# A mixture of experts whose norm, routing and row transfers run in eight batches, with a region of fixed room for each expert

**Profiler page.** The page is one execution under the profiler, slowest core; times in us unless marked ns, Lnnn a source line. Parts: engine busy times, 40 slices in busy tenths (PEclk is TensorE's granted clock), DMA queues, the critical chain, the costliest instruction groups (busy, mean ns, idle before and its releaser), DMA issues.

```text
span 2144.0 us, 65325 instructions
## 1 busy us (share of the span) xinstructions
PE 1688.6 (79%) x21901; PEld 1435.9 (67%) x21965; DVE 1482.0 (69%) x3807; ACT 1309.0 (61%) x4126; POOL 1493.2 (70%) x2112
## 2 busy tenths in 40 slices
PE   3888888799999667999997999989000199999990
PEld 3777777688888554666665788876000199999990
DVE  3666666588887895888885888877400087777776
ACT  3777777566665686888885777756111266666650
POOL 7999999577776676888885666648388655555550
PEclk9999999999999997999999999995555599999995
DMA  9500000000000004666764000000011111111118
GB/s 303 111 2 2 2 2 2 10 17 19 17 18 12 1 2 128 211 205 208 208 202 113 19 20 19 20 8 1 19 52 51 48 48 49 50 50 51 49 44 239
DMA packets 116212, 141.15 MB, mean 66 GB/s; under 512 B 14449, under 2 KB 90802, under 8 KB 115634
## 3 DMA queue, kind: packets, MB, share of 16 engines
q1 hardware_dynamic: 107442, 119.39, 19.8%
q0 software_dynamic: 8448, 17.58, 2.5%
HBM read 72.39 MB, written 64.54 MB: 64 GB/s over the span
## 4 chain that ended last, share of the span: by engine, by line
PE 38%; POOL 10%; DVE 7%; issue 3%; DMA 2%; ACT 1%; SPq 0%; POOLq 0%; DVEq 0%; ACTq 0%
PE bank L1098 11%; POOL sorted_rows L571 6%; PE bank L1106 6%; PE bank L1237 5%; PE bank L1251 5%; DVE arena L997 3%; POOL arena L537 3%; PE bank L1194 2%; PE bank L1153 2%; DVE mx L1002 2%; PE bank L1297 2%; PE bank L1135 1%; PE bank L1269 1%; DMA arena<-y_tok 1%; PE bank L1167 1%
## 5 line engine op out<-in xcount | busy, mean ns | idle before, releaser
L695 ACT ACTIVATE arena<-bank 128x512 f32<-128x512 f32 x384 | 230.5, 600 | 193.6 <-PE bank L1237 193.3
L1251 PE MATMUL bank<-v,arena 128*64 128x64 f32 x8192 | 294.9, 225 | 0.0
L1251 PEld LDWEIGHTS bank<-v,arena 128*64 128x64 f32 x8192 | 259.6, 138 | 39.1 <-issue 31.0
L1098 PE MATMUL bank<-xn,arena 128*128 128x128 f32 x2176 | 268.1, 277 | 0.6 <-ACT arena L745 0.6
L1237 PE MATMUL bank<-w_sb,arena 128*128 128x128 f32 x1536 | 244.9, 282 | 24.7 <-POOL arena L537 19.3
L543 POOL TENSOR_TENSOR root<-ss,half 128x20 f32<-128x20 f32 x64 | 262.4, 4100 | 0.0
L1098 PEld LDWEIGHTS bank<-xn,arena 128*128 128x128 f32 x2176 | 256.5, 194 | 0.9 <-issue 0.9
L1237 PEld LDWEIGHTS bank<-w_sb,arena 128*128 128x128 f32 x1536 | 165.6, 142 | 99.9 <-POOL arena L537 47.9
L665 ACT COPY v<-bank 64x64 f32<-64x64 f32 x1024 | 216.7, 212 | 20.1
L563 POOL TENSOR_TENSOR held<-half 128x1 f32<-128x1 f32 x200 | 89.2, 446 | 187.0 <-DVE o_sb L889 136.6
L438 POOL TENSOR_TENSOR arena<-kT,headmask_sb 128x512 f32<-128x512 f32 x192 | 200.2, 1043 | 10.7 <-ACT kT L649 5.8
(11 more groups left out here) (175 smaller groups left out, 4521.1 us busy)
## 6 DMA issues: line engine op xcount, KB each, us to landing
pos_dram<-arena SPq DMA_DIRECT2D x64, 512.0 KB, 3.0
arena<-pos_dram SPq DMA_DIRECT2D x128, 256.0 KB, 4.2
sorted_rows<-arena SPq DMA_DIRECT2D x4, 2244.0 KB, 25.4
arena<-sorted_rows SPq DMA_DIRECT2D x136, 66.0 KB, 1.8
ctx_sb<-in_ctx_in SPq DMA_DIRECT2D x128, 64.0 KB, 1.8
arena<-y_tok SPq DMA_DIRECT2D x32, 256.0 KB, 4.2
w_sb<-in_w SPq DMA_DIRECT2D x3, 2048.0 KB, 14.6
out<-x_sb SPq DMA_DIRECT2D x16, 256.0 KB, 3.9
```

The source lines that it names most:

```text
L695: act.activation(pT[:, k % 2, half * HALF:(half + 1) * HALF], bank[:, 7, :], ACT.Exp, scale=SCALE).then_inc(s["pT_out"], 1)
L1098: mm = pe.matmul(bank[:, 1 + 2 * (k % 2) + n, c * P:(c + 1) * P], w_now[:, k % 2, n, c * P:(c + 1) * P], rows_T[:, k, :], start=True, stop ...
L1251: mm = pe.matmul(half_rows(pv_ps, b)[:, g * PVW:g * PVW + PVN], pT[:, k % 2, g * P + b * S:g * P + (b + 1) * S], v2[:, k, b * PVB + g * PV ...
```

**Starting point.**

| | before |
|---|---|
| time, median of 3 | 2143.18 us (2140.93 to 2145.07) |
| the profiled execution: time, span | 2145.96 us, 2144.0 us |
| PE, DVE, ACT, POOL busy | 1688.6, 1482.0, 1309.0, 1493.2 us |
| chain that ended last | PE 38%, POOL 10%, DVE 7% of the span |
| `sorted_rows` L571 on that chain | 6% of the span |
| fill of `sorted_rows` | 4 transfers of 2244.0 KB, 25.4 us to land |

**Computes.**

```python
x = x + attention_0(layernorm(x)); x = x + cross_attention_0(layernorm(x), ctx)
x = x + gated_ffn_0(layernorm(x))
x = x + attention_1(layernorm(x)); x = x + cross_attention_1(layernorm(x), ctx)
xt = layernorm(x)                                   # 8192 x 128
logits = xt @ Wr + br                               # 8192 x 8
pr, idx = top_k(logits, 2);  w = softmax(pr)
cw = einsum('tk,tke->te', w, one_hot(idx, 8))
for e in range(8):
    h = silu(xt @ W1[e] + b1[e]) * (xt @ W2[e] + b2[e])   # 128 -> 512
    y = y + (h @ W3[e] + b3[e]) * cw[:, e:e+1]            # 512 -> 128
x = x + y
```

**Change tried.** The room of `sorted_rows` grows from 136 to 520 tiles: expert e owns the 64 tiles from 64 e on, so a row's place doesn't depend on the counts of other experts. Norm, routing and row transfers go in eight batches of eight tiles. The normed rows are written to `x_all` by VectorE itself. A running count of each expert's rows (`cum16`) goes from batch to batch, and TensorE adds it into the ranks. The list of the 136 tiles, now with the tile of `sorted_rows` that each one reads, is made after the last batch; SP reads that tile's number before each load. The fill is five larger transfers. VectorE works out a row's way back with two operations in place of one. The core of the diff:

```diff
+BATCH = 8
+FILLS = 5
...
+    batches = tiles // BATCH
+    room = E * tiles + E
...
-        sorted_rows = nc.dram_tensor("sorted_rows", [etiles * P, RW], F32, kind="Internal").ap()
+        sorted_rows = nc.dram_tensor("sorted_rows", [room * P, RW], F32, kind="Internal").ap()
...
-            for k in range(SLOTS):
-                sp.dma_start(sorted_rows.rearrange("(t k p) d -> k p t d", p=P, k=SLOTS)[k],
-                             pad_rows[:, k, :].unsqueeze(1).broadcast_to([P, etiles // SLOTS, RW])).then_inc(rows_zero, 16)
+            blocks = room // SLOTS // FILLS
+            fill = sorted_rows.rearrange("(t p j) d -> p t (j d)", p=P, j=SLOTS)
+            for n in range(FILLS):
+                sp.dma_start(fill[:, n * blocks:(n + 1) * blocks, :],
+                             pad_rows[:, :, :].rearrange("p j d -> p (j d)").unsqueeze(1).broadcast_to([P, blocks, SLOTS * RW])).then_inc(rows_zero, 16)
...
+                sp.reg_load(tile_at[k], row_tile[0:1, bass.ds(t, 1)])
                 at_least(sp, s["row_xpose"], t - 3)
                 at_least(sp, s["y_dest"], t - 3)
-                sp.dma_start(rows_in[:, k, :], sorted_rows[bass.ds(t * P, P), :]).then_inc(row_ld[k], 16)
+                sp.dma_start(rows_in[:, k, :], sorted_rows[bass.ds(sp.snap(tile_at[k], min_val=0, max_val=room - 1) * P, P), :]).then_inc(row_ld[k], 16)
...
+            sp.wait_ge(s["assigned"], 2)
...
+                def powers(n):
+                    at = slice(n * BATCH, (n + 1) * BATCH)
+                    pool.wait_ge(s["stats"], (n + 1) * BATCH)
+                    pool.tensor_tensor(veps_all[:, at], mv_all[:, at, 1], eps[:, 0:1].broadcast_to([P, BATCH]), ALU.add).then_inc(s["rstd_self"], 1)
+                    pool.wait_ge(s["rstd_self"], n + 1)
+                    pool.tensor_tensor(rstd_all[:, at], veps_all[:, at], half[:, 0:1].broadcast_to([P, BATCH]), ALU.pow).then_inc(s["rstd"], 1)
...
+                    pool.wait_ge(s["placed"], t // BATCH + 1)
...
-                    pipeline(pool, [(norm_power, L["ln"])], tiles)
-                    pool.wait_ge(rows_zero, 16 * SLOTS)
-                    pool.wait_ge(s["placed"], 1)
-                    pipeline(pool, [(spread_out, 0)], tiles)
+                    for n in range(3):
+                        powers(n)
+                    pool.wait_ge(rows_zero, 16 * FILLS)
+                    for n in range(batches):
+                        for t in range(n * BATCH, (n + 1) * BATCH):
+                            spread_out(t, t % SLOTS, t // SLOTS)
+                        if n + 3 < batches:
+                            powers(n + 3)
...
-                def keep_rows(t, k, q):
-                    act.wait_ge(s["xn"], t + 1)
-                    act.copy(x_all[:, bass.ds(t * P, P)], xn[:, k, :]).then_inc(s["kept"], 1)
...
-                    act.wait_ge(s["kept"], tiles)
+                    act.wait_ge(s["xn"], t + 1)
...
-                    pipeline(act, [(keep_rows, L["f1"]), (moe_x_out, L["f1"])], tiles)
-                    act.wait_ge(s["route"], ROUTE_DEN)
+                    for n in range(batches + 1):
+                        if n < batches:
+                            for t in range(n * BATCH, (n + 1) * BATCH):
+                                moe_x_out(t, t % SLOTS, t // SLOTS)
+                        if n:
+                            for t in range((n - 1) * BATCH, n * BATCH):
+                                row_out(t, t % SLOTS, t // SLOTS)
+                    act.wait_ge(s["chosen"], batches)
                     act.activation(top[:, 4, :], top[:, 5, :], ACT.Exp).then_inc(s["second"], 1)
-                    act.wait_ge(s["placed"], 1)
-                    pipeline(act, [(row_out, 0)], tiles)
+                    act.wait_ge(s["assigned"], 2)
...
+            def stats(n):
+                for t in range(n * BATCH, (n + 1) * BATCH):
+                    dve.wait_ge(resid_sem(subs["m"]), subs["m"].base + t + 1)
+                    dve.bn_stats(st[:, t % SLOTS, :], tile_of(t)).then_inc(s["stats_self"], 1)
+                    dve.wait_ge(s["stats_self"], t + 1)
+                    dve.bn_aggr(mv_all[:, t, :], st[:, t % SLOTS, :]).then_inc(s["stats"], 1)
+
+            def normalize(n):
+                dve.wait_ge(s["rstd"], n + 1)
+                dve.wait_ge(s["stats"], (n + 1) * BATCH)
+                for t in range(n * BATCH, (n + 1) * BATCH):
+                    dve.tensor_scalar(x_all[:, t * P:(t + 1) * P], tile_of(t), mv_all[:, t, 0:1], rstd_all[:, t:t + 1], ALU.subtract, ALU.mult)\
+                       .then_inc(s["xn"], 1)
...
+            def route_batch(n):
+                of = slice(n * BATCH, (n + 1) * BATCH)
+                by_tile = lambda b: bank[:, b, 0:BATCH * E].rearrange("p (t e) -> p t e", e=E)
+                dve.wait_ge(s["logits"], (n + 1) * BATCH)
+                then(dve.tensor_tensor(lg, by_tile(1 + n % 2), br_sb[:, :].unsqueeze(1).broadcast_to([P, BATCH, E]), ALU.add))
+                pick(lg, m1, hot)
+
+                then(dve.scalar_tensor_tensor(l2, hot, -1.0e30, lg, ALU.mult, ALU.add))
+                pick(l2, m2, hot2)
+                then(dve.tensor_tensor(den[:, of], m2, m1, ALU.subtract))
+                dve.tensor_tensor(chosen[:, of, :], hot, hot2, ALU.add).then_inc(s["chosen"], 1)
+                dve.wait_ge(s["chosen"], n + 1)
+                then(dve.tensor_reduce(tally[:, 0, :], chosen[:, of, :].rearrange("p t e -> p e t"), AX.X, ALU.add))
+                then(dve.tensor_tensor(cum16[:, n + 1, :], cum16[:, n, :], tally[:, 0, :], ALU.add))
+
+                dve.wait_ge(s["counted"], n + 1)
+                then(dve.tensor_tensor(at, by_tile(3 + 3 * (n % 2)), region, ALU.add))
+                for c, one_hot in enumerate((hot, hot2)):
+                    then(dve.tensor_tensor(one_hot, one_hot, at, ALU.mult))
+                    then(dve.tensor_reduce(first, one_hot, AX.X, ALU.add))
+                    if c:
+                        dve.tensor_copy(place[:, of, c], first).then_inc(s["placed"], 1)
+                        dve.wait_ge(s["placed"], n + 1)
+                    else:
+                        then(dve.tensor_copy(place[:, of, c], first))
+
+            stats(0)
+            stats(1)
+            normalize(0)
+            for n in range(batches):
+                if n + 2 < batches:
+                    stats(n + 2)
+                if n + 1 < batches:
+                    normalize(n + 1)
+                route_batch(n)
+
+            dve.wait_ge(s["second"], 1)
             then(dve.tensor_scalar(den, w2c, 1.0, None, ALU.add))
...
+            dve.wait_ge(s["summed"], 1)
+            then(dve.tensor_copy(tally[:, 1, :], bank[:, 5, 0:E]))
...
+            dve.tensor_copy(expert_of[:, :], expert_f[:, :]).then_inc(s["assigned"], 1)
+            then(dve.tensor_tensor(upto, upto, left[0:1, :].unsqueeze(1).broadcast_to([1, etiles, E]), ALU.mult))
+            then(dve.tensor_reduce(row_tile_f[:, :], upto, AX.X, ALU.add))
+            then(dve.tensor_tensor(row_tile_f[:, :], row_tile_f[:, :], etile_no[:, :], ALU.add))
+            dve.tensor_copy(row_tile[:, :], row_tile_f[:, :]).then_inc(s["assigned"], 1)
...
-                dve.tensor_copy(y_to[:, n:n + 1], rows_in[:, k, P:P + 1]).then_inc(s["y_dest"], 1)
+                dve.tensor_scalar(y_pad[:, n:n + 1], rows_in[:, k, P:P + 1], float(TOP * tiles * P), float(k * P), ALU.is_ge, ALU.mult).then_inc(s["y_pad"], 1)
+                dve.wait_ge(s["y_pad"], t + 1)
+                dve.tensor_tensor(y_to[:, n:n + 1], y_pad[:, n:n + 1], rows_in[:, k, P:P + 1], ALU.add).then_inc(s["y_dest"], 1)
...
+                def moe_xpose(t):
+                    pe.wait_ge(s["xn"], t + 1)
+                    at_least(pe, s["xT"], t - 1)
+                    pe.transpose(bank[:, 4 * (t % 2), 0:P], x_all[:, t * P:(t + 1) * P], ident).then_inc(s["xpose"], 1)
+
+                def router(t):
+                    pe.wait_ge(s["xT"], t + 1)
+                    at_least(pe, s["placed"], t // BATCH - 1)
+                    at = t % BATCH * E
+                    pe.matmul(bank[:, 1 + t // BATCH % 2, at:at + E], xT[:, t % SLOTS, :], wr_sb[:, :], start=True, stop=True).then_inc(s["logits"], 1)
+
+                def count(n):
+
+
+                    pe.wait_ge(s["chosen"], n + 1)
+                    ranks = bank[:, 3 + 3 * (n % 2), 0:BATCH * E]
+                    first = n * BATCH
+                    pe.matmul(ranks, before16[:, :], chosen[:, first:first + BATCH, :].rearrange("p t e -> p (t e)"), start=True, stop=False,
+                              skip_group_check=True)
+                    for j in range(BATCH - 1):
+                        pe.matmul(ranks[:, (j + 1) * E:].rearrange("p (t e) -> p t e", e=E), ones16[:, :],
+                                  chosen[:, first + j, :].unsqueeze(1).broadcast_to([P, BATCH - 1 - j, E]), start=False, stop=False, skip_group_check=True)
```

(126 more changed lines are left out.)

**After the run.** Run time went down by 2.7%.

The changed kernel takes 2085.38 us (median of 4 runs, 2084.55 to 2085.86) beside 2144.12 us for the kernel before on the same chip: a ratio of 0.9726, 95% interval 0.9709 to 0.9742, 58.7 us off. The forecast was 2112 us, 2096 to 2129.

What follows compares the result with a forecast made beforehand. The handoff between engines was to bound the batches (period 25 us), TensorE the experts: 1470 + 7 x 25 + 23 is 1668, loads at about 1673 instead of 1703, 30 us off, so 2112 us, 8 in 10 between 2096 and 2129.

Steps and rivals of the forecast that it cites:

- the routing of seven batches hides under the transfers: Between last attention layer and experts: norm, transposes, router and routing chain of seven batches run under GpSimd's row transfers.
- the transfers keep their pace: GpSimd's row transfers before the experts stay as they are: 64 tiles x 2.64 = 169 us.
- the larger fill at the start, and one more VectorE step per expert tile, are free: The fill lies at the start under work without transfers; VectorE's extra step per expert tile fits its idle time.
- The first transfer at 1470 us: After batch 0 passes norm, transposes and routers, GpSimd's first row transfer comes at about 1470 us instead of 1533.
- 0.9 us per tile for transpose and router: Pace put for statistics, normalising, transposes and routers of two batches before the first transfer; also 7 us for eight tiles.
- A period of 25 us: Batch to batch: 13 us to last row copy, 7 for eight tiles, 4 to 5 for ranks and places; transfers take 21.
- rows down at about 1650 us with GpSimd alone as the bound: End of the row transfers if only GpSimd bounds them, at about 1650 us; the prediction did not expect that much.
- the tile list would end 5 us after the rows: Before the experts: the list waits behind the last row copies, ending a little after the rows (1668); loads at about 1673.
- the forecast 1673 us: Start of the experts' loads, put at about 1673 us instead of 1703.
- The forecast's way to a slower kernel: Four-engine handoffs cost each batch 5 us more; 30 us periods and a late tile list give about 2150 us; slower 0.04.

**Why the forecast had the direction right and half the size.**

The cause of the 58.7 us is the overlap. Before, GpSimd issued no row transfer until all 64 tiles were routed, at 1533.58 us; with regions of fixed room a row's place depends only on the tiles ahead of it, so the transfers start when eight tiles are routed, at 1461.94 us, and the routing of the other 56 runs beside them. With every new form kept and only the overlap taken out, the kernel took 2145.2 us, as long as before (ratio 1.0007, 0.9997 to 1.0016); from the start of the mixture to its first transfer it needed 90.6 us, the kernel before 91.5.

- That the routing of seven batches hides under the transfers, and that the transfers keep their pace: right. 128 of them took 124.7 us of GpSimd before and 126.3 after, and the tiles still follow each other every 2.64 us.
- That the larger fill at the start, and one more VectorE step per expert tile, are free: nothing speaks against it. The fill grew from 4 transfers of 2244 KB to 5 of 6864 KB, and the mixture begins at 1441.17 us instead of 1442.07. The kernels of the experiments, with the same fill, begin it between 1441.55 and 1444.42, so a cost of 1 or 2 us would not be seen; no run takes the fill alone. From the experts' first matmul on, the changed kernel takes 434.9 us and the kernel before 436.4.
- The first transfer at 1470 us: 8 us too late, it was issued at 1461.94. The term was mis-sized, for about half of it by 0.9 us per tile for transpose and router: two batches of eight tiles took 10.4 us where 14.4 were put. The 0.9 us was the pace of the old code. There each transpose went to one PSUM bank and waited for ScalarE to copy the tile before out of it, and each router matmul went to another single bank and waited for VectorE to do the same. The new code alternates between two banks for the transposes and leaves the logits of a whole batch in their bank, and the tiles follow every 0.63 us:

```profile
1475.45 0.45 PE L1344 MATMUL bank<-w_sb,arena 128*128 128x128 f32 x1
...
1476.71 0.45 PE L1344 MATMUL bank<-w_sb,arena 128*128 128x128 f32 x1
```

  These are the transposes of every second tile, 1.26 us apart, on TensorE at a granted clock of 0.5 (the lower of its two levels, 1.2 GHz) in both kernels. Which of the two single banks held the old pace is not shown: in the old trace the next transpose starts 0.15 us after ScalarE's copy ends, the next router matmul 0.14 us after VectorE's, and no run takes one away alone. The Trainium skill ("Perfetto Trace Analysis", Matmuls) states that independent groups of matmuls should rotate through different PSUM banks, so that the evacuation of one overlaps the next. This trace agrees, 0.63 us per tile beside 0.9, without telling the two banks apart.
- A period of 25 us, set by the handoff from ScalarE (a batch's row copies, then transposed copies) through TensorE (routers, ranks) to VectorE (the next batch's places): this step failed, and with it the largest part of the forecast (7 x 25 + 23 = 198 us from the first transfer to the last landing; it took 181.6). The handoff was named rightly, but its length was not. Its first part was right, 12.3 us to a batch's last row copy where 13 was forecast; eight transposed copies took 4.6 us, not 7 (the 0.9 us again), ranks and places 2.3, not 4 to 5. With twenty idle copies of ScalarE put into the handoff the period became 27.96 us; less their 8.68 that is 19.3 us, below what GpSimd needs for itself.
- What does set the period is GpSimd, which the sum gave only its transfers: 21.1 us per batch, and 2.0 us of norm powers in five of the eight. 8 x 21.1 + 5 x 2.0, with 2.66 for the last landing, is 181.5 us, beside 181.6 measured; so close is partly chance, as the last transfer starts before its batch's 21.1 us are over and one transfer took 1 us longer than usual. With the powers cut to additions the batches came every 21.9 us instead of 23.1 and the kernel took 2079.2 us, 6.2 less. The prediction's other figure, rows down at about 1650 us with GpSimd alone as the bound, does not follow from its own terms either: 1470 + 169 and a landing of 2.3 us are 1641. With the powers it would have been about 1651.
- That the tile list would end 5 us after the rows: 4 us too much. The list of expert tiles does wait behind the last row copies, and takes 11 us from there, but it ends at 1643.23 us, level with the rows, which are down at 1643.5; the loads start at 1644.36:

```profile
1631.96 0.25 ACT L787 ACTIVATE top<-top 128x64 f32<-128x64 f32 x1
...
1643.01 0.22 DVE L916 CAST row_tile<-row_tile_f 1x136 int32<-1x136 f32 x1
1644.36 3.75 SPq L423 DMA_DIRECT2D arena<-sorted_rows  x5
```

The three misses add up: 8 us at the start, 16.4 in the periods, 4 at the end are 28.4 of the 28.6 us by which the loads start ahead of the forecast 1673 us. The rest of the kernel came out as forecast, bound by TensorE. The forecast's way to a slower kernel, a handoff that makes periods of 30 us, was never near: with periods of 28 us the kernel still took 2120.31 us.

**What to carry to other kernels.**

When stages of different engines are put side by side, write out for each engine all that it does in one period, small steps too, and beside it the length of the handoff that goes round through the others; the longer of the two sets the pace, and here they were 23.1 and 19.3 us. Don't carry a pace per tile into new code without asking what made it: if it was a wait for a single buffer, and the new code has two, it is gone. A loop that is suspected of binding can be measured by putting a known delay into it until it does.

**What had not been expected of the hardware.**

A power of 128x8 on GpSimd took 1.67 us, one of 128x1 0.55 to 0.59, and one of 128x20 4.1, so doing eight of them at once saved less than two thirds of their time.

One row transfer near the end of the stretch took twice its usual 0.97 us, beside a VectorE step with two inputs in SBUF on a single partition (timeline of the changed kernel):

```profile
1637.05 1.28 DVE L908 TENSOR_TENSOR v<-spans,etile_no 1x1088 f32<-1x1088 f32 x1
1637.15 2.02 POOL L596 DMA_INDIRECT sorted_rows<-arena,place  x1 [0.30 <-issue]
```

It stood at 2.01 or 2.02 us in each of the four other runs of the new code too, 0.10 or 0.11 us behind the start of the same step; and in all five the last transfer, beside another such step, took 1.34. The Trainium skill ("SBUF — State Buffer", Who interferes with whom) states that a VectorE instruction with two SBUF inputs contends with a GpSimd instruction that reads SBUF. The transfer reads its row numbers from `place` in SBUF, and the 2.02 us agree with that. The section counts this kind of instruction among those that were not seen to stall GpSimd's own DMA; here a transfer stretched beside one, and the measurement decides. No run here isolates it. Over all 128 transfers it costs little (986 ns on average beside 974).

Among the experts the same shows for a GpSimd instruction of 128x1 (`held`). In the kernel before it begins 0.11 us behind VectorE's product of two SBUF tiles and ends 0.05 us after it:

```profile
1801.70 0.68 DVE L883 TENSOR_TENSOR arena<-arena 128x512 f32<-128x512 f32 x1
1801.81 0.62 POOL L563 TENSOR_TENSOR held<-half 128x1 f32<-128x1 f32 x1 [1.20 <-DVE o_sb L889]
```

In the changed kernel VectorE's extra step puts it ahead of that product, and it takes 0.18 us; now the transfer to `y_tok` behind it falls beside the product and takes 1.32 us:

```profile
1801.32 0.18 POOL L580 TENSOR_TENSOR held<-half 128x1 f32<-128x1 f32 x1 [1.13 <-DVE o_sb L950]
...
1801.43 0.68 DVE L944 TENSOR_TENSOR arena<-arena 128x512 f32<-128x512 f32 x1
1801.65 1.32 POOL L604 DMA_INDIRECT y_tok<-o_sb,y_to  x1 [0.16 <-DVE y_to L929]
```

TensorE is the bound there (busy all of the time from 1740 to 2020 us), and the kernel's time does not show it.
